# Sixteen routing steps of a mixture-of-experts layer: fifteen of them moved into the causal attention

## The chip, the cores and the metric

One core of one Trainium2 chip. The metric is the device time of one launch in microseconds, the median of several runs. The engines are PE (TensorE, matmul), DVE (VectorE), ACT (ScalarE), POOL (GpSimd) and SP (SyncE, which here only issues DMAs).

## What is computed

The input x is 16 batches of 512 tokens of 128 numbers, float32. Two layers stand behind each other:

```
x = x + layernorm(attention_a(layernorm(x)))      # 16 heads of 8, latent k and v, decayed scores
n = layernorm(x)
h = n + attention_f(rmsnorm(n, g1))               # 16 heads of 8, rotary, causal
r = rmsnorm(h, g2)
logits = r @ w_router                             # 8 experts
topw, topi = top_k(softmax(logits), 2);  topw = topw / sum(topw)
y = h + sum over the two chosen experts of topw * (silu(r @ wg) * (r @ wu)) @ wd
x = x + layernorm(y)
```

The routing is the part from `r` to the two experts and weights of each token. It also needs, for each expert, the place of the token among those that chose the same expert, counted over all tokens before it, and the rows of 132 floats (the normalised token, its weight, its name) written to that place of a table in DRAM.

## The kernel before

The program has three stages: an attention program that handles the 16 batches of the decayed attention and then the 16 of the causal one, a fallback behind a branch that is not taken, and an experts program.

**Attention program.** Each engine runs a stream of bodies (`run_stream`), one for each batch and kind, and one at either end. A body has four groups (`g` 0 to 3, one of four heads each), and a group 16 units (`u` 0 to 15: 4 heads by 4 tiles of 128 queries). In every unit PE makes a 128x512 score tile for the maxima of this batch (`score_for_max`, L447) and one for the softmax (`score_minus_max`, L470); DVE takes the row maxima (L742); ACT takes the exponential (L615); after every fourth unit POOL masks four diagonal blocks (`mask`, L868), and PE sums values over them (`sum_values`, L488) five units later. The softmax half of a batch runs two groups behind its maxima, so groups 0 and 1 of a body finish the batch before. At fixed units stand the other steps: the preparation of the next batch (normalising in group 0; x is transposed and multiplied by the weights for queries and keys in groups 1 and 2) and the end of the last one (the output projection at unit 2 of group 3, the sum `y` at unit 3 on DVE, L727). All these steps pass through one PSUM tensor, `bank`, in the order of PE's program (`take_bank`).

The keys of the next batch end in a chain that crosses four engines and the DMA queue: in group 2 DVE writes the rotated part at unit 2 (L815), POOL adds it at unit 3 (L928, signals `scaled_ready`), ACT rounds the sum at unit 7 (L642), DVE takes the rest at unit 8 (L821), ACT rounds that at unit 9 (L646), POOL makes the third part at unit 10 (L934, signals `part2_ready`), SP stores the parts (L339), and reads them back into `near` (L344). Unit 0 of the next body waits on PE for `near_loaded`. At the start of every group POOL first splits the 64 maxima into three parts (`split_maxima`, L879 to L888).

**Experts program.** SP loads all of h (L1114, L1119) and the constants. Then for each batch n: `moments` (DVE), `root` (POOL), `normalise` (DVE) and a scaled copy (ACT), four transposes and the router's product (`read_in`, PE), the exponentials (ACT), `choose`, `weigh` and `aim` (DVE), `count` (PE, matmuls with an upper triangle and with ones), and eight indirect DMAs of 128 rows (`scatter`, POOL, L1547). A batch's scatters have to land before the batch after the next can overwrite the same `picked` tiles. After the last batch DVE builds the table of tiles, SP writes eight fillers behind the experts' regions (L1127), and 39 tiles of 512 rows run through the experts. At the end a loop over the 16 batches adds the returned rows to h (`sum_up`, DVE, L1491 and L1495), takes their moments (L1510, L1515), makes the root on POOL (L1576, L1580), a shift on DVE (L1501), normalises on ACT (L1289) and adds the first layer's result on POOL (L1571, in `close`).

Nothing is scheduled by a tool: each engine's order is the order in which the loops above emit it.

```
def finishing(b, g, par, ka, kp):
    if g < 2:
        return (b - 1, g + 2, 1 - par, kp) if kp else None
    return (b, g - 2, par, ka) if ka else None
...
                    for u in range(UNITS):
                        if now and u % HEADS_PER_GROUP == HEADS_PER_GROUP - 1:
                            mask(now, u // HEADS_PER_GROUP)
...
SPLIT_AT = {DECAYED: [(1, 6), (1, 9), (2, 2), (2, 6)], CAUSAL: [(1, 12), (2, 7)]}
```

## Time and profile before

| what | value |
|---|---|
| runs shown | 2782.33, 2786.31 and 2788.38 us, median 2786.31 |
| profiled execution, own time | 2767.14 us |
| its span, first to last instruction | 2765.4 us |
| PE busy | 2046.2 us, 74% of the span |
| DVE, ACT, POOL busy | 66%, 56%, 45% |
| granted TensorE clock, mean | 0.888 of full |
| decayed attention | up to about 1170 us |
| causal attention | about 1170 to 2057 us |
| routing | 2064 to 2383 us |
| 39 expert tiles | 2383 to 2679 us |
| last loop over the batches | 2679 to 2765 us |

A busy share is a mean over five stages with different limits, so a stage's cost is read from its own stretch. Times in the rows below are microseconds from the span's start.

### The profile page before, as it was taken

Reading aid. Unit: us, or ns where it says so; the run is one execution under the profiler, and the core shown is the slowest. Engines: PE = TensorE matmul, PEld = TensorE weight load, DVE = VectorE, ACT = ScalarE, POOL = GpSimd, SP = SyncE. Lnnn points to the kernel's source line nnn. Section 1 sums busy time; section 2 is a strip of 40 time slices with the busy share of each in tenths; the row PEclk is TensorE's granted clock in tenths of the full one; section 3 lists DMA queues with packets and bytes.
Section 4 is the critical chain, followed back from the end, with each engine's and each line's share of the span. In section 5 each row is a group of like instructions: output and inputs, shape, how many; then the busy total and the mean of one; then the engine's idle time right before and its main releaser. Section 6 shows DMA issues by size and latency. Waiting matters only on the chain. (4 is left out here: it accounts for less than half of the span.)

```text
span 2765.4 us, 60471 instructions
## 1 busy us (share of the span) xinstructions
PE 2046.2 (74%) x15467; PEld 879.2 (32%) x15467; DVE 1815.1 (66%) x6236; ACT 1539.5 (56%) x2969; POOL 1234.3 (45%) x2050
## 2 busy tenths in 40 slices
PE   2888888888888888898889888888861111599960
PEld 1233222222222222322222222222221111488850
DVE  3788878787878777676667667666623332466656
ACT  1687777777777777765556556555631111244423
POOL 1354545454545454443334333333314555455556
PEclk9999999999999999998999989998975555799985
DMA  4334444443444444243233423342214000332224
GB/s 117 97 106 111 110 103 113 107 122 99 115 106 106 107 105 105 69 93 75 66 75 87 83 63 70 83 96 63 63 28 168 29 28 30 105 114 89 76 72 141
DMA packets 246413, 248.53 MB, mean 90 GB/s; under 512 B 21750, under 2 KB 216136, under 8 KB 245896
## 3 DMA queue, kind: packets, MB, share of 16 engines
q1 hardware_dynamic: 236968, 225.80, 32.2%
q0 software_dynamic: 9088, 18.89, 2.1%
q8 instruction: 111, 1.82, 0.3%
q14 instruction: 246, 2.02, 0.2%
HBM read 130.95 MB, written 115.20 MB: 89 GB/s over the span
## 5 line engine op out<-in xcount | busy, mean ns | idle before, releaser
L615 ACT ACTIVATE probs<-score_b 128x640 f32<-128x640 f32 (+4 forms) x2048 | 1117.4, 569 | 617.3 <-PE score_b L470 337.6
L742 DVE CUSTOM_DVE_ANT_0 junk<-score_a,decay 128x512 bf16<-128x512 f32 x1024 | 683.1, 686 | 225.9 <-PE score_a L447 213.5
L447 PE MATMUL score_a<-near 48*128 48x512 bf16 x1552 | 602.5, 401 | 228.9 <-DVE maxima L742 156.1
L488 PE MATMUL heads_sum<-probs,values 128*9 128x256 f32 (+3 forms) x6144 | 538.1, 454 | 0.1
L470 PE MATMUL score_b<-near 51*128 51x512 bf16 x1024 | 378.2, 409 | 44.7 <-ACT probs L615 37.6
L447 PEld LDWEIGHTS score_a<-near 48*128 48x128 bf16 x1552 | 144.7, 94 | 768.9 <-DVE maxima L742 532.2
L742 DVE CUSTOM_DVE_ANT_0 junk<-score_a,causal 128x128 bf16<-128x128 f32 (+3 forms) x528 | 252.0, 487 | 171.2 <-PE score_a L447 144.5
L868 POOL TENSOR_SCALAR_AFFINE_SELECT probs<-probs 128x512 f32<-128x512 f32 x256 | 163.5, 639 | 414.6 <-ACT probs L615 414.2
L861 POOL TENSOR_SCALAR_AFFINE_SELECT probs<-probs 128x512 f32<-128x512 f32 x256 | 176.1, 688 | 366.8 <-ACT probs L615 366.7
L464 PE MATMUL score_b<-near 51*128 51x128 bf16 (+3 forms) x1024 | 305.4, 307 | 1.7 <-ACT probs L615 0.4
L466 PE MATMUL score_b<-far 51*128 51x512 bf16 (+3 forms) x1024 | 294.5, 302 | 0.0
L742 DVE CUSTOM_DVE_ANT_0 junk<-score_b,causal 128x128 bf16<-128x128 f32 x496 | 235.3, 487 | 87.5 <-PE score_b L447 84.7
L1562 POOL DMA_INDIRECT returned_rows<-y_out,rows x156 | 152.9, 980 | 148.8 <-DVE y_out L1466 111.4
L1547 POOL DMA_INDIRECT gathered_rows<-picked,target x128 | 129.0, 1008 | 134.0 <-issue 133.2
L488 PEld LDWEIGHTS heads_sum<-probs,values 128*9 128x9 f32 x6144 | 118.2, 90 | 221.0 <-issue 204.9
L1165 PE MATMUL turn_ps<-eye,picked 128*128 128x128 f32 x64 | 17.8, 434 | 228.3 <-DVE picked L1329 228.3
L742 DVE DVE_READ_ACCUMULATOR2_ANT maxima<- 128x1 f32 x2048 | 168.6, 82 | 0.0
L447 PE MATMUL score_b<-near 48*128 48x512 bf16 x496 | 164.3, 402 | 1.6 <-DVE maxima L742 1.1
L863 POOL TENSOR_SCALAR_AFFINE_SELECT probs<-probs 128x512 f32<-128x512 f32 x256 | 163.4, 638 | 0.0
L1282 ACT ACTIVATE gated<-gate_ps 128x512 f32<-128x512 f32 x117 | 69.7, 595 | 156.7 <-PE gate_ps L1206 155.3
L470 PEld LDWEIGHTS score_b<-near 51*128 51x128 bf16 x1024 | 81.6, 94 | 183.3 <-ACT probs L615 157.1
L934 POOL TENSOR_TENSOR parts<-scaled,parts 128x512 bf16<-128x512 f32 x96 | 111.1, 1157 | 51.2 <-ACT parts L646 51.1
(200 smaller groups left out, 3098.9 us busy)
## 6 DMA issues: line engine op xcount, KB each, us to landing
near<-split_terms SPq DMA_DIRECT2D x128, 384.0 KB, 7.9
split_terms<-parts SPq DMA_DIRECT2D x96, 384.0 KB, 3.1
split_terms<-parts SPq DMA_DIRECT2D x96, 256.0 KB, 3.1
far<-split_terms SPq DMA_DIRECT2D x256, 96.0 KB, 2.5
split_terms<-parts SPq DMA_DIRECT2D x96, 128.0 KB, 3.3
rows<-gathered_rows SPq DMA_DIRECT2D x39, 264.0 KB, 2.7
x_in<-in_x SPq DMA_DIRECT2D x32, 256.0 KB, 3.2
rows<-returned_rows SPq DMA_DIRECT2D x32, 256.0 KB, 3.4
```

Of the source, the lines that this page charges most:

```text
L447: nc.tensor.matmul(ps[:, 0:keys], head_rows(par, Q_UP, h, TERM_ROWS)[:, P * qt:P * (qt + 1)], head_rows(par, K_DOWN, h, TERM_ROWS)[:, 0:ke ...
L464: nc.tensor.matmul(ps[:, SEQ - cut:SEQ], head_rows(par, K_DOWN, h, ROWS)[:, keys], head_rows(par, Q_UP, h, ROWS)[:, 0:cut], start=True, st ...
L466: nc.tensor.matmul(ps[:, SEQ:2 * SEQ - P * kt], head_rows(par, K_UP, h, ROWS)[:, keys], head_rows(par, Q_DOWN, h, ROWS)[:, P * kt:SEQ], st ...
L470: nc.tensor.matmul(ps[:, SEQ:2 * SEQ], head_rows(par, K_DOWN, h, ROWS)[:, keys], head_rows(par, Q_UP, h, ROWS)[:, :], start=True, stop=True)\
L488: last = nc.tensor.matmul(heads_sum[32 * j:32 * j + HD + 1, first:end], values[par][:, kt, HEADS_PER_GROUP * g + j, :], probs[:, slot, at: ...
L615: nc.scalar.activation(probs[:, u, 0:wide], score_b[u % 2][:, first:first + wide], ACT.Exp).then_inc(b_exped, 1)
L742: nc.vector.tensor_tensor_reduce(out=junk[:, u % 4, 0:keys], in0=ps[:, 0:keys], in1=table, scale=1.0, scalar=NEG, op0=op, op1=ALU.max, acc ...
L861: nc.gpsimd.affine_select(out=low, in_=low, compare_op=ALU.is_ge, fill=0.0, base=0, pattern=[[0, HEADS_PER_GROUP], [-1, P]], channel_multi ...
L863: nc.gpsimd.affine_select(out=high, in_=high, compare_op=ALU.is_ge, fill=0.0, base=-1, pattern=[[0, HEADS_PER_GROUP], [1, P]], channel_mul ...
L868: nc.gpsimd.affine_select(out=diag, in_=diag, compare_op=ALU.is_ge, fill=0.0, base=0, pattern=[[0, HEADS_PER_GROUP], [1, P]], channel_mult ...
L1547: nc.gpsimd.indirect_dma_start(t["gathered"], bass.IndirectOffsetOnAxis(ap=target[n % 2][:, k, c:c + 1], axis=0), picked[n % 2][k][:, c, : ...
L1562: nc.gpsimd.indirect_dma_start(t["returned"], bass.IndirectOffsetOnAxis(ap=rows[i % 8][:, c, TOKEN_AT:TOKEN_AT + 1].bitcast(U32), axis=0), ...
```

## The change

Fifteen of the sixteen batches are routed inside the causal attention, and the experts program routes only the last.

- The moments of `y` of batch m are taken by DVE in group 3 of the body in which `y` is made (units 7 to 11), the root by POOL at unit 12. In the body after that, PE transposes the normalised tokens at unit 8 of group 0 and makes the logits at unit 12; ACT copies and scales at units 4, 6 and 8 and takes the exponentials at unit 15. DVE chooses, weighs and aims at units 0 to 15 of group 1 and 0 and 1 of group 2, with PE's count at unit 12 of group 1. All of PE's steps go through `bank`.
- POOL issues the batch's eight scatters in the third group (`g == 2`), two behind each mask, ahead of whatever else stands at that unit. The first pair also writes the tokens' names.
- The constants for it are loaded at the start: 6 more DMAs. The causal stream has two more bodies written out and one turn fewer of its loop of two bodies.
- The experts program loads only the last batch of h first, then the constants, the parameters of the experts and the spare fillers; the other 15 batches of h are loaded between the tiles' rows. Its routing is one batch long.
- In the last loop, DVE's shift of batch n - 1 now stands behind the moments of batch n, not ahead of them.

```diff
@@ attention_program, PE
+                        if routed(b, kp):
+                            c = b - 2 - decayed
+                            if (g, u) == (0, 8):
+                                take_bank(ht_taken, c + 1)
+                                pe.wait_ge(picked0, c + 1)
+                                for qt in range(QT):
+                                    last = nc.tensor.transpose(bank[:, P * qt:P * (qt + 1)], picked[par][0][:, qt, 0:D],
+                                                               ident[:, :])
...
+                            if (g, u) == (0, 12):
...
+                            if (g, u) == (1, 12):
+                                take_bank(numbered, 4 * c + 2)
@@ ACT
+                            if (g, u) in ((0, 4), (0, 6)):
...
+                            if (g, u) == (0, 8):
+                                act.wait_ge(ht_made, c + 1)
...
+                            if (g, u) == (0, 15):
+                                act.wait_ge(e_in_ready, c + 1)
@@ DVE
+                        if kp == CAUSAL and ka:
+                            mean_square_of_result(q - decayed, g, u)
+                        if routed(b, kp):
+                            route_tokens(b - 2 - decayed, par, g, u)
@@ POOL
+            def scatter(c, par, m):
+                k, qt = divmod(m, QT)
+                if m == 0:
+                    for other in range(PICKS):
+                        wait_apart(pool, pool_passed, renamed, c)
+                        last = nc.gpsimd.tensor_copy(picked[par][other][:, :, TOKEN_AT].bitcast(U32), names[:, other, :])
+                    last.then_inc(named, 1)
+                    wait_apart(pool, pool_passed, scattered[1 - par], 64 * (c + par))
+                    pool.sem_inc(picked_free, 1)
+                    wait_apart(pool, pool_passed, named, c + 1)
+                    nc.gpsimd.tensor_scalar(names[:, :, :], names[:, :, :], float(SEQ), None, ALU.add).then_inc(renamed, 1)
+                    wait_apart(pool, pool_passed, targets_ready, c + 1)
+                    wait_apart(pool, pool_passed, picked0, c + 1)
+                    wait_apart(pool, pool_passed, picked1, c + 1)
+                nc.gpsimd.indirect_dma_start(
...
                         if now and u % HEADS_PER_GROUP == HEADS_PER_GROUP - 1:
                             mask(now, u // HEADS_PER_GROUP)
+                        if routed(b, kp) and g == 2 and u % 4 == 3:
+                            scatter(b - 2 - decayed, par, u // 2 - 1)
+                            scatter(b - 2 - decayed, par, u // 2)
...
+            wait_apart(pool, pool_passed, scattered[0], 16 * PICKS * QT * (BATCH // 2))
+            wait_apart(pool, pool_passed, scattered[1], 16 * PICKS * QT * (BATCH // 2 - 1))
@@ run_stream
-            if first == 0:
-                body(1, 1, kind, kind, kind)
-                body(2, 0, kind, kind, kind)
-                first = 2
+            if first == 0 or kind == CAUSAL:
+                body(first + 1, 1, kind, kind, kind)
+                body(first + 2, 0, kind, kind, kind)
+                first += 2
@@ experts_program, DVE
-            for n in range(BATCH):
-                exponents(n)
-                if n + 2 < BATCH:
-                    moments(n + 2)
-                choose(n)
-                if n + 1 < BATCH:
-                    normalise(n + 1)
-                weigh(n)
-                aim(n)
+            moments(BATCH - 1)
+            normalise(BATCH - 1)
+            exponents(BATCH - 1)
+            choose(BATCH - 1)
+            weigh(BATCH - 1)
+            aim(BATCH - 1)
...
             for n in range(BATCH):
                 sum_up(n)
-                if n > 0:
-                    shift(n - 1)
                 dve.wait_ge(second_added, n + 1)
...
-                wait(dve, out_shift, n - 1)
+                wait(dve, out_rstd, n - 1)
                 for c in range(QT):
                     last = nc.vector.bn_aggr(mom2[n % 2][:, c, :], bn2[n % 2][:, c, :])
                 last.then_inc(out_moments, 1)
+                if n > 0:
+                    shift(n - 1)
```

POOL's order at the start of group 2 of a causal body, before: the split of the maxima ends, then come the first mask, the sum for the keys (`scaled`, L928), the second mask, the third part of the keys (`parts`, L934) and two masks.

```order
L888 TENSOR_TENSOR max_parts<-minus_max,max_parts 128x8x2 [waits max_chain]
L868 AFFINE_SELECT probs<-probs 128x4x128 [waits b_exped]
L928 TENSOR_TENSOR scaled<-scaled 128x512 [waits krot_taken]
L868 AFFINE_SELECT probs<-probs 128x4x128 [waits b_exped]
L934 TENSOR_TENSOR parts<-scaled,parts 128x512 [waits part1_ready]
L868 AFFINE_SELECT probs<-probs 128x4x128 [waits b_exped] x2
```

The same place of a routed body after the change (`att_names` and `att_picked` are the tokens' names and rows, `att_target` their places in the table).

```order
L1117 TENSOR_TENSOR max_parts<-minus_max,max_parts 128x8x2 [waits max_chain]
L1097 AFFINE_SELECT probs<-probs 128x4x128 [waits b_exped]
L1126 CAST att_picked_0<-att_names 128x4
L1126 CAST att_picked_1<-att_names 128x4
L1131 TENSOR_SCALAR att_names<-att_names 128x8 [waits att_named]
L1135 DMA gathered_rows<-att_picked_0,att_target 73216x132 [waits att_picked1,att_picked0,att_targets_ready]
L1135 DMA gathered_rows<-att_picked_0,att_target 73216x132
L1191 TENSOR_TENSOR scaled<-scaled 128x512 [waits krot_taken]
L1097 AFFINE_SELECT probs<-probs 128x4x128 [waits b_exped]
L1135 DMA gathered_rows<-att_picked_0,att_target 73216x132 x2
L1197 TENSOR_TENSOR parts<-scaled,parts 128x512 [waits part1_ready]
L1097 AFFINE_SELECT probs<-probs 128x4x128 [waits b_exped]
```

Three small operations and two scatters now stand ahead of the sum for the keys, and two more scatters ahead of their third part; the other four follow the last two masks.

DVE's order in one turn of the last loop, before.

```order
L1491 TENSOR_TENSOR acc<-h_all,rows 128x512
L1495 TENSOR_TENSOR acc<-acc,rows 128x512
L1501 SCALAR_TENSOR_TENSOR out_shift<-out_moments,out_rstd 128x4
L1510 BN_STATS out_bn<-acc 128x6 x4
L1515 BN_AGGR out_moments<-out_bn 128x2 x4
```

And after the change.

```order
L1725 TENSOR_TENSOR acc<-h_all,rows 128x512
L1729 TENSOR_TENSOR acc<-acc,rows 128x512
L1742 BN_STATS out_bn<-acc 128x6 x4
L1747 BN_AGGR out_moments<-out_bn 128x2 x4
L1735 SCALAR_TENSOR_TENSOR out_shift<-out_moments,out_rstd 128x4
```

The shift moved behind the moments, so the moments of a batch no longer stand behind POOL's root of the batch before.

## Rows read from the trace of the kernel before

**Rows 1.** Busy time by stretch, the routing stage: engines (x instructions), PEclk, DMA share, GB/s.
```profile
2200.00:2300.00 100.00, 19.03 (x152) 16.51 (x152) 37.48 (x185) 11.76 (x32) 53.25 (x58) 0.50 0.09 29
```
**Rows 2.** First and last start of the 128 scatters of the routing.
```profile
L1547 POOL DMA_INDIRECT gathered_rows<-picked,target x128: 967/974/1234, 2091.2 to 2374.7; - x128
```
**Rows 3.** Timeline, routing: start, duration, engine, line, operation.
```profile
2064.13 0.36 SPq L1114 DMA_DIRECT2D h_all<-kept_h  x1
...
2080.47 0.23 ACT L1259 ACTIVATE e<-e_in 128x32 f32<-128x32 f32 x1 [2.42 <-DVE e_in L1341]
...
2095.49 0.97 POOL L1547 DMA_INDIRECT gathered_rows<-picked,target  x1 [0.30 <-issue]
...
2351.45 0.23 ACT L1259 ACTIVATE e<-e_in 128x32 f32<-128x32 f32 x1 [3.67 <-DVE e_in L1341]
...
2361.92 10.01 SPq L1127 DMA_DIRECT2D gathered_rows<-in_filler  x8
...
2377.84 8.06 SPq L1134 DMA_DIRECT2D rows<-gathered_rows  x8
...
2383.35 1.65 PE L1206 MATMUL gate_ps<-h_parts,w_parts 128*128 128x512 f32 x3 [1.56 <-DVE h_parts L1458]
```
**Rows 4.** DMA issues: count, KB each, median us to landing.
```profile
gathered_rows<-in_filler SPq DMA_DIRECT2D x8, 264.0 KB, 3.6
```
**Rows 5.** Busy time by stretch, groups 0 to 3 of causal bodies, then 0 and 1.
```profile
1752.10:1771.60 19.50, 15.52 (x91) 4.16 (x91) 10.64 (x49) 8.45 (x20) 5.76 (x14) 0.74 0.08 24
...
1787.20:1797.90 10.70, 9.99 (x77) 3.13 (x73) 8.70 (x34) 8.19 (x20) 5.96 (x12) 1.00 0.40 143
1797.90:1810.30 12.40, 10.24 (x78) 4.24 (x76) 8.21 (x33) 7.15 (x18) 3.62 (x10) 1.00 0.97 147
1810.30:1826.20 15.90, 14.79 (x91) 4.12 (x91) 10.47 (x48) 8.47 (x20) 5.78 (x13) 0.79 0.08 24
1826.20:1841.80 15.60, 13.50 (x80) 3.79 (x81) 11.01 (x45) 9.18 (x22) 5.95 (x11) 1.00 0.12 35
```
**Rows 6.** Timeline, the keys' chain in one causal body.
```profile
1789.12 0.64 POOL L868 TENSOR_SCALAR_AFFINE_SELECT probs<-probs 128x512 f32<-128x512 f32 x1
1789.72 1.27 POOL L928 TENSOR_TENSOR scaled<-scaled 128x512 f32<-128x512 f32 x1
...
1791.34 0.61 ACT L642 ACTIVATE parts<-scaled 128x512 bf16<-128x512 f32 x1
...
1793.62 1.16 POOL L934 TENSOR_TENSOR parts<-scaled,parts 128x512 bf16<-128x512 f32 x1 [1.39 <-ACT parts L646]
...
1798.77 1.87 SPq L344 DMA_DIRECT2D near<-split_terms  x4
...
1810.97 0.39 PE L447 MATMUL score_a<-near 48*128 48x512 bf16 x1 [2.20 <-DMA near<-split_terms]
```
**Rows 7.** Timeline, ACT at the loop's turn.
```profile
1755.63 0.60 ACT L615 ACTIVATE probs<-score_b 128x512 f32<-128x512 f32 x1 [4.27 <-issue]
```
**Rows 8.** Timeline: POOL's last mask of the attention, and one constant's DMA at the start.
```profile
3.59 0.43 SPq L312 DMA_DIRECT2D g<-in_g  x1
...
2048.15 0.64 POOL L868 TENSOR_SCALAR_AFFINE_SELECT probs<-probs 128x512 f32<-128x512 f32 x1 [2.97 <-ACT probs L615]
```
**Rows 9.** The last loop: duration ns min/median/max, first and last start, forms.
```profile
L1576 POOL TENSOR_SCALAR out_small<-out_moments x16: 229/575/576, 2685.3 to 2753.9; 128x4 f32<-128x4 f32 x16
L1580 POOL TENSOR_TENSOR out_rstd<-out_small,half x16: 1037/1450/1464, 2685.9 to 2754.2; 128x4 f32<-128x4 f32 x16
L1571 POOL TENSOR_TENSOR acc<-acc,x_all x16: 1255/1257/1263, 2690.9 to 2758.2; 128x512 f32<-128x512 f32 x16
L1501 DVE SCALAR_TENSOR_TENSOR out_shift<-out_moments,out_rstd x16: 162/1220/1222, 2687.4 to 2755.3; 128x4 f32<-128x4 f32 x16
```
**Rows 10.** The last loop by line: busy us, mean ns of one, idle before.
```profile
L1495 DVE TENSOR_TENSOR acc<-acc,rows 128x512 f32<-128x512 f32 x16 | 11.1, 691 | 0.8 <-DMA rows<-returned_rows 0.3
```
**Rows 11.** Scatters of the expert tiles, POOL.
```profile
L1562 POOL DMA_INDIRECT returned_rows<-y_out,rows x139: 970/974/1087, 2399.8 to 2648.8; - x139
```

More of the change, by code:

```diff
@@ L63 @@
 PREP_CHAIN = {DECAYED: 2, CAUSAL: 3}
+TOKENS = BATCH * SEQ
+PICKS = 2
+TILE = SEQ
+TILES = (PICKS * TOKENS - EXPERTS) // TILE + EXPERTS
+REGION = TOKENS + TILE
+UNUSED = EXPERTS * REGION
+SPARE = TILES - PICKS * TOKENS // TILE
+FILL = (EXPERTS + SPARE) * TILE
+WEIGHT_AT, TOKEN_AT, ROW = D, D + 1, D + 4
+PARAMS = 2 * HIDDEN + HC * D
+ROUTE = 10
 def max_tile(u):
@@ L288, in attention_program, with routed @@
         y_stored = sem("y_stored")
+        route_setup = sem("route_setup")
+        h_stats, squared = sem("att_prep_dve"), sem("att_squared")
+        mean_ready, rooted = sem("att_mean_ready"), sem("att_rooted")
+        picked0, picked1, picked_free = sem("att_picked0"), sem("att_picked1"), sem("picked_free")
+        ht_made, ht_taken = sem("att_ht_made"), sem("att_ht_taken")
+        logits_made, e_in_ready, e_ready = sem("att_logits_made"), sem("att_e_in_ready"), sem("att_e_ready")
+        route, chosen_ready, counted = sem("att_route"), sem("att_chosen_ready"), sem("att_counted")
+        weighed, targets_ready, numbered = sem("att_weighed"), sem("att_targets_ready"), sem("att_numbered")
+        named, renamed = sem("att_named"), sem("att_renamed")
+        scattered = [sem(f"att_scattered{i}") for i in range(2)]
+        logits = bank[:, 0:QT * EXPERTS].rearrange("p (t e) -> p t e", t=QT)
+        place_ps, total_ps = logits, bank[:, QT * EXPERTS:(QT + 1) * EXPERTS]
+        def routed(b, kp):
+            return kp == CAUSAL and not (isinstance(b, int) and b - 2 < decayed)
         block = ctx.enter_context(nc.Block())
@@ L297, in attention_program @@
                   (shrink, t["shrink" if decayed else "sines"]),
-                  (decay, t["decay"]), (causal, t["causal"])]
+                  (decay, t["decay"]), (causal, t["causal"]),
+                  (router, t["w_router"]), (g2, t["g2"].rearrange("(d a) -> d a", a=1)), (earlier, t["earlier"]),
+                  (region_at, t["region_at"])]
+        ROUTE_CONSTS = [(lower[:, :, :], t["lower"]), (names[:, :, :], t["first_names"])]
         wk_in, wv_in = xr[:, 0, :], xr[:, 1, :]
@@ L703, in _, with set_up @@
                                                  ALU.is_lt))
+            def set_up(n, ins):
+                ins.then_inc(route_setup, 1)
+                dve.wait_ge(route_setup, n)
+            set_up(1, nc.vector.memset(ones_bf[:, :], 1.0))
+            set_up(2, nc.vector.tensor_copy(earlier_bf[:, :], earlier[:, :]))
+            for i in range(2):
+                for k in range(PICKS):
+                    last = nc.vector.memset(picked[i][k][:, :, D:ROW], 0.0)
+            set_up(3, last)
@@ L1128, in _ @@
             sp.wait_ge(filled, 16 * (EXPERTS + 1))
-            for done in scattered:
-                sp.wait_ge(done, 16 * PICKS * QT * BATCH // 2)
+            sp.wait_ge(scattered, 16 * PICKS * QT * (BATCH // 2))
             for i in range(TILES):
@@ L1244, in read_in @@
                 act.wait_ge(rooted, n + 1)
-                act.wait_ge(h_loaded[n % 2], 16 * (n // 2 + 1))
-                wait(act, scattered[n % 2], 16 * PICKS * QT * (n // 2))
                 for c in range(QT):
-                    last = nc.scalar.activation(picked[n % 2][1][:, c, 0:D], h_all[:, n, c, :], ACT.Copy,
+                    last = nc.scalar.activation(picked[n % 2][1][:, c, 0:D], h_all[:, BATCH - 1, c, :], ACT.Copy,
                                                 scale=rms[n % 3][:, c:c + 1])
@@ L1253, in read_in @@
                 nc.scalar.activation(h_t[n % 2][:, :], turn_ps[:, :], ACT.Copy, scale=g2[:, 0:1]).then_inc(ht_taken, 1)
-            read_in(0)
-            for n in range(BATCH):
-                act.wait_ge(e_in_ready, n + 1)
-                wait(act, weighed, n)
-                nc.scalar.activation(e[:, :, :], e_in[:, :, :], ACT.Exp).then_inc(e_ready, 1)
-                if n + 1 < BATCH:
-                    read_in(n + 1)
+            read_in(BATCH - 1)
+            act.wait_ge(e_in_ready, BATCH)
+            nc.scalar.activation(e[:, :, :], e_in[:, :, :], ACT.Exp).then_inc(e_ready, 1)
             def upper(i):
@@ L1486, in _ @@
             give_back(LAST)
+            dve.wait_ge(rest_loaded, 16 * (BATCH - 1))
             def sum_up(n):
@@ L1522, in _ @@
             pool.wait_ge(half_ready, 1)
-            pool.wait_ge(ready, 4)
+            pool.wait_ge(ready, 3)
             def root(n):
@@ L1549, in scatter @@
                             picked[n % 2][k][:, c, :], None, bounds_check=UNUSED - 1, oob_is_err=False)\
-                          .then_inc(scattered[n % 2], 16)
-            root(0)
-            root(1)
-            for n in range(BATCH):
-                if n + 2 < BATCH:
-                    root(n + 2)
-                scatter(n)
+                          .then_inc(scattered, 16)
+            root(BATCH - 1)
+            scatter(BATCH - 1)
             for i in range(TILES):
```

254 lines of the change are left out of this document (200 added, 54 removed).

## The prediction

> **What bounds the kernel now.** I read the busy time by stretch first. In the routing stage no engine is busy: in 100 us PE works 19.0, DVE 37.5, ACT 11.8, POOL 53.3, at half the TensorE clock [rows 1]. The 128 scatters there run from 2091.2 to 2374.7 [rows 2], 283.5 us for 15.5 batches, 18.3 us a batch. A scatter takes 0.97 us and 0.30 of gap [rows 3], so eight fill 10.2 us; the rest is one scatter's landing and the chain behind it, which waits for the tiles to be free. The stage is a latency chain of 319.2 us, from 2064.13 to the first expert matmul at 2383.35 [rows 3].
>
> Next the causal attention. Its groups 0 to 3 take 15.9 (19.5 where the loop turns), 15.6, 10.7 and 12.4 us, 54.6 or 58.2 a body [rows 5]; the longer one has ACT idle for 4.27 us with nothing to wait for, at the loop's turn [rows 7]. PE is busy for 10.0 of 10.7 us in group 2, DVE for 11.0 of 15.6 in group 1 [rows 5]. The timeline shows what ends a body: PE's first score of the next one waited 2.20 us for `near` [rows 6]. So the keys' chain sets the length of a body from group 2 on, and it has no slack. Within it POOL's sum for the keys starts at 1789.72, the moment the mask ahead of it is over (1789.12 and 0.64): POOL itself is what that chain waits for [rows 6].
>
> **The routing stage.** For one batch the chain is: start to exponentials 16.3 us (2064.13 to 2080.47), exponentials to the first filler 10.5 (2351.45 to 2361.92, as in the last batch now), eight fillers 10.0 [rows 3] and about 3.1 until the last has landed (3.6 less its own issue) [rows 4], tile load to first expert matmul 5.5 (2377.84 to 2383.35) [rows 3]. Sum 45.4. The one batch's scatters, 10.2 us beside the tables and the fillers, are done first, and so are the parameters, which are issued some 20 us earlier than before. If the fillers waited for nothing, 35 would be left; if DMAs of parameters and fillers got in each other's way, 55. Gain 319.2 - 45.4 = **273.8 us**.
>
> **The keys' chain in a routed body.** 13 bodies route a batch and also prepare the next one. In each, POOL now does three small operations and two scatters between the mask and the sum for the keys. A small POOL operation takes 0.23 us alone [rows 9], three and their handovers some 1.3; two scatters take 2.54, the first up to 0.26 more (1234 against 974 ns) [rows 2]. That is 4.1 us on a chain without slack. Between the sum's end (1791.0) and the third part (1793.62) POOL had 2.6 us for one mask [rows 6]; mask and two scatters need 3.2, 0.6 more. ACT waits at its unit 7 for the sum, with its exponentials behind it, and PE stops with it: the masks and sums of group 2 move along and cost nothing of their own. The last four scatters fall into the time in which `near` is loaded, with the DMA engines 97% busy [rows 5]; a scatter's 128 rows of 528 bytes are 68 KB, four of them 0.27 MB beside the 1.8 MB that 147 GB/s move in that stretch. I take 1.2 us. Chain: 5.9 us. Bounds 4 (nothing but POOL's order) and 8 (the split of the maxima, behind the last two scatters, makes PE late in group 3 as well).
>
> **Groups 0 and 1.** By rows 1 a batch's routing is 3.5 us of PE at half clock, 2.2 of ACT, 6.9 of DVE. PE's and ACT's parts stand in group 0, where each waits for the other by turns, and the transposes, the scaled copy and the next user of `bank` follow each other within two units: I take 3. Of DVE's part the order puts two thirds, 4.5 us, into group 1, whose 4.6 idle us [rows 5] it would fill to the last; PE's use of `bank` at unit 14 waits for DVE's unit 13. I take 2.6. Bounds: 1, if idle time takes nearly all of it, and 12.6, all three added. DVE's moments in group 3 and POOL's root there are hidden behind the wait for `near`.
>
> So a body costs 5.9 + 5.6 = 11.5 us, 13 of them **149.5**. The last two bodies prepare no keys. The one before the last costs 6. In the last, POOL's final mask ends at 2048.8 [rows 8]; then the small operations, eight scatters and the landing (3.1 from the last one's start, 2374.7 to 2377.84 [rows 2, 3]) end at 2062.1, and the program's end waits for it. Nothing, as 2062.1 lies ahead of 2064.13, up to the whole 10.2: I take 3, and 3 for its groups. **12** in all. One turn of the loop less saves 19.5 - 15.9 = **3.6** [rows 5].
>
> **Start and last loop.** Six more DMAs of 0.43 us of issue [rows 8] stand ahead of the first load of x: **2.6**, at least 0. In the last loop a turn takes 4.5 us (2690.9 to 2758.2 in 15 turns); the shift takes 0.16 us alone and 1.22 beside POOL's addition of 1.26, the root 1.04 alone and 1.45 beside DVE [rows 9]. So POOL's operations and DVE's of two operands from SBUF run one after the other, and a turn can't fall below 0.23 + 1.04 + 1.26 on POOL [rows 9] plus two additions of 0.69 [rows 10] and the shift of 0.16: 4.07. The moments now run beside POOL, so I take this floor: 15 x 0.45 = **7** gained; 0 at the least. The Trainium skill (SBUF — State Buffer, SBUF: two separate sides) calls the two engines' shared ports an exclusive lock, held for a whole instruction. By that rule, the trace agrees; without it POOL alone would be the floor, and the turn 1.5 us shorter.
>
> **Sum.** 2767.1 - 273.8 + 149.5 + 12 - 3.6 + 2.6 - 7 = 2646.8 us for the profiled execution, 120.3 less than its own 2767.1. That execution lies 19 us below the median of the runs shown, 2786.3, so the forecast for the median is **2666 us**. A difference of 0.2%, 5.6 us, is about what can be told from none.
>
> **Rivals.**
> *The causal stage takes it in cheaply* (0.20). A body costs 5.5 us: 4.5 of chain, and 1 because PE stands before `near` anyway and starts the next body at full clock. For it: DVE, ACT and POOL are idle for a third or more of a body. Against: group 0 has its idle time in PE's waits for ACT, and ACT gets more. 13 x 6 = 78 us less: 2588.
> *Two chains add up* (0.16). A body costs 18: groups 0 and 1 pay nearly all of the 12.6, as `bank` serves three more users in a fixed order, and the longer stops lower the clock for longer; group 0, behind the wait for `near`, runs at 0.79 of the clock now, the others at 1.00 [rows 5]. 13 x 6.5 = 84 more: 2750. The Trainium skill (TensorE: Matmul & The Clock Gate, Part 1) says that a monitor halves the clock of an idle PE; the drop behind the 2.20 us wait agrees.
> *The scatters starve* (0.03), the other side. If a scatter cannot be issued while DVE works on SBUF, each waits for a DVE operation or two, 0.69 each [rows 10]. At 1.38 more for each of 120 scatters, on a chain without slack, 166 us are added: 2832, slower than before; it decides from 1.0 us each. Against it: 974 ns in the median and 1234 at most while DVE routes [rows 2], 1087 at most beside the expert tiles [rows 11]. The Trainium skill (SBUF — State Buffer, A bandwidth-pool intuition that's wrong) gives 620 ns alone and 3100 beside a DVE copy of its two-port mode; by it, as an estimate, every second scatter so met would bring this case about, and no row here shows one.
> *It does not do what it says* (0.01). The order shows eight scatters in each of the bodies and eight in the experts program; what is left is a wait that makes the streams run apart, at 2786.
>
> **How the numbers follow.** 0.60 for the forecast, whose own range is 2621 to 2711 (a body at 8 to 15 us). The cheap case reaches below it, the sum of chains above: with half of each, the range is **2590 to 2730**. Faster by over 0.2%: 0.96, within 0.2%: 0.01, slower: 0.03.
>
> **What would show it.** First expert matmul some 45 us after the experts program's first load. Bodies of 64 to 72 us. POOL's sum for the keys some 4 us after the mask ahead of it, ACT idle before its rounding at unit 7 for about as long, PE idle at unit 0 for `near` still 1 to 4 us. Group 1 with DVE busy for 90% or more. Scatters at 0.97 us. A turn of the last loop at 4.1 us. The prediction is wrong if bodies without a wait for `near` are as long, if scatters take 2 us, or if the first tile waits for DMAs of parameters.

## The result and the profile after

The change takes the kernel from 2784.3 us (2761.4 to 2788.4) to **2745.3 us** (2730.0 to 2751.5), a ratio of 0.988 (0.985 to 0.991). Forecast were 2666 and a range of 2590 to 2730: the sign was right, the gain is a third of the one forecast. The profiled execution has a span of 2740.5 us against 2765.4.

Stage by stage, from the traces (starts of the same instructions in both):

| stretch | before, us | after, us | difference | forecast |
|---|---|---|---|---|
| start to the first load of x | 17.1 | 19.6 | +2.5 | +2.6 |
| first attention, first to 31st load of x | 1078.0 | 1090.2 | +12.2 | 0 |
| from there to the first `y` of the causal attention | 141.8 | 139.9 | -1.9 | 0 |
| 13 bodies that route and prepare | 729.5 | 963.5 | +234.0 | +145.9 |
| the last two and the program's end | 97.7 | 119.7 | +22.0 | +12 |
| routing stage, to the first expert matmul | 319.2 | 45.2 | -274.0 | -273.8 |
| expert tiles and last loop | 382.1 | 362.4 | -19.7 | -7 |

The routing stage fits to 0.3 us [rows 3]. What follows is the timeline of the change around it: SP's queue and PE.

```profile
2332.93 0.36 SPq L1366 DMA_DIRECT2D h_all<-kept_h  x1
...
2359.59 9.53 SPq L1376 DMA_DIRECT2D gathered_rows<-in_filler  x8
2372.81 8.06 SPq L1382 DMA_DIRECT2D rows<-gathered_rows  x8
...
2378.08 1.65 PE L1453 MATMUL gate_ps<-h_parts,w_parts 128*128 128x512 f32 x3 [1.56 <-DVE h_parts L1690]
```

The bodies do not fit: 74.1 us in the mean instead of 56.1, 18.0 more (with the 3.6 us of the saved loop turn put back, 18.3). Busy time by stretch, cut where PE begins the first sum over values of a group (its unit 8, so a row runs from unit 8 of one group to unit 8 of the next): first the kernel before, then the change. The columns are stretch, length, busy time of PE, weight loads, DVE, ACT and POOL with their instructions, granted clock, DMA share, GB/s.

```profile
1790.99:1802.88 11.89, 11.20 (x85) 4.15 (x84) 9.13 (x37) 8.78 (x23) 4.73 (x11) 1.00 0.47 116
1802.88:1817.69 14.81, 12.53 (x81) 4.07 (x80) 9.02 (x43) 8.04 (x21) 5.47 (x12) 0.83 0.67 104
1817.69:1833.06 15.37, 13.08 (x82) 3.70 (x81) 10.07 (x43) 8.21 (x20) 4.52 (x11) 0.94 0.07 19
1833.06:1845.56 12.50, 11.68 (x78) 3.36 (x76) 10.15 (x39) 7.96 (x20) 6.56 (x11) 1.00 0.25 85
```

```profile
1977.30:1994.97 17.67, 13.64 (x86) 4.82 (x85) 9.15 (x37) 8.91 (x22) 13.39 (x18) 0.79 0.49 120
1994.97:2009.97 15.00, 13.54 (x86) 4.79 (x85) 10.73 (x53) 9.04 (x24) 7.73 (x14) 0.84 0.51 91
2009.97:2030.60 20.63, 17.15 (x90) 5.40 (x88) 12.78 (x53) 8.81 (x21) 4.30 (x10) 0.75 0.05 14
2030.60:2052.01 21.41, 18.47 (x93) 4.52 (x91) 12.34 (x50) 8.32 (x20) 6.97 (x14) 0.58 0.14 50
```

The last row of each is the plainest: from group 1 to group 2, 12.50 us became 21.41. PE's instructions went from 78 to 93, small ones for the most part (the counts are 128x8), but its busy time from 11.68 to 18.47, as the granted clock fell from 1.00, the 2.4 GHz level throughout, to 0.58, most of it at the 1.2 GHz level. What PE waited for in two bodies, in us for both together, times and longest: the two longest waits of the kernel before, then the five of the change.

```profile
PE score_b L470 <- ACT probs L615: 5.3, 11, 1.6
PE score_a L447 <- DMA near<-split_terms: 4.5, 2, 2.3
```

```profile
PE bank L580 <- POOL max_parts L1117: 6.3, 2, 3.2
PE bank L613 <- DVE expert_base L916: 3.7, 2, 1.9
PE score_b L537 <- ACT probs L709: 3.6, 7, 1.7
PE bank L652 <- DVE o L1015: 2.7, 2, 1.3
PE bank L660 <- DVE o L1015: 2.2, 2, 1.1
```

Four of the change's five are new (the third is not), and all four stand ahead of a PE step that goes through `bank`. The wait for `near`, which ended every body before [rows 6], is gone in 12 of the 13 bodies (the first still has 2.31 us). The longest wait of the change is this one on POOL, in the timeline of the change:

```profile
1987.58 0.66 POOL L1097 TENSOR_SCALAR_AFFINE_SELECT probs<-probs 128x512 f32<-128x512 f32 x1
1988.41 0.99 POOL L1135 DMA_INDIRECT gathered_rows<-att_picked,att_target  x1 [0.17 <-issue]
1989.70 0.97 POOL L1135 DMA_INDIRECT gathered_rows<-att_picked,att_target  x1 [0.30 <-issue]
1990.69 0.30 POOL L1108 TENSOR_SCALAR minus_max<-maxima 128x16 f32<-128x16 f32 x1
...
1992.41 0.22 POOL L1117 TENSOR_TENSOR max_parts<-minus_max,max_parts 128x16 bf16<-128x16 f32 x1 [0.18 <-POOL max_parts L1115]
```

The last two scatters of group 2 stand between its last mask and the split of the maxima, and PE's transposes of these at unit 6 of group 3 wait 3.16 us. The first two reach PE through ACT, which waits for the keys' sum before it goes on with its exponentials:

```profile
1979.86 0.63 ACT L755 ACTIVATE parts<-scaled 128x512 bf16<-128x512 f32 x1 [2.31 <-POOL scaled L1191]
```

And this is one of the small steps that hold `bank`, PE's product for the keys at unit 14 of group 1 and DVE ahead of it:

```profile
2039.62 2.08 PE L613 MATMUL bank<-x_t,wk_f 128*128 128x512 f32 x2 [1.85 <-DVE expert_base L916]
```

```profile
2037.94 0.69 DVE L967 CUSTOM_DVE_ANT_0 junk<-score_a,causal 128x512 bf16<-128x512 f32 x1 [1.15 <-PE score_a L514]
2038.56 0.08 DVE L967 DVE_READ_ACCUMULATOR2_ANT maxima<- 128x1 f32 x1
2038.56 0.69 DVE L1046 TENSOR_TENSOR scaled<-scaled,parts 128x512 f32<-128x512 f32 x1
2039.16 0.18 DVE L909 TENSOR_TENSOR att_place<-bank,expert_base 128x32 f32<-128x32 f32 x1
2039.27 0.23 DVE L914 TENSOR_TENSOR att_picked<-att_share,att_total 128x4 f32<-128x4 f32 x2
2039.41 0.15 DVE L916 TENSOR_TENSOR expert_base<-expert_base,bank 128x8 f32<-128x8 f32 x1
```

DVE's three steps on the counts last 0.4 us. But in its order they stand behind the maxima of unit 13, for which DVE waits for PE (1.15 us), and behind a subtraction of 0.69; and PE, one unit on, waits for DVE. Two engines that share one tile in a fixed order wait for each other by turns.

### The profile page after: what moved, and what is told of

Read it like the earlier page. It is cut to its first block and busy times, and to the rows that moved or that the text cites. A ratio compares the mean times of both kernels' runs of the same rounds, so it can differ in the third digit from the quotient of the medians.

```text
span 2740.5 us, 59972 instructions
## 1 busy us (share of the span) xinstructions
PE 2179.8 (80%) x15467; PEld 895.0 (33%) x15467; DVE 1805.8 (66%) x6242; ACT 1536.7 (56%) x2969; POOL 1242.2 (45%) x2065
## 5 line engine op out<-in xcount | busy, mean ns | idle before, releaser
L514 PE MATMUL score_a<-near 48*128 48x512 bf16 x1552 | 638.7, 425 | 201.4 <-DVE maxima L967 154.4
L555 PE MATMUL heads_sum<-probs,values 128*9 128x256 f32 (+3 forms) x6144 | 593.1, 493 | 0.5 <-POOL probs L1097 0.5
L537 PE MATMUL score_b<-near 51*128 51x512 bf16 x1024 | 432.8, 469 | 40.0 <-ACT probs L709 33.4
L555 PEld LDWEIGHTS heads_sum<-probs,values 128*9 128x9 f32 x6144 | 119.7, 91 | 238.9 <-issue 221.5
L514 PE MATMUL score_b<-near 48*128 48x512 bf16 x496 | 188.1, 460 | 0.4 <-DVE maxima L967 0.4
L1523 ACT ACTIVATE gated<-gate_ps 128x512 f32<-128x512 f32 x117 | 69.6, 595 | 156.3 <-PE gate_ps L1453 155.2
L1135 POOL DMA_INDIRECT gathered_rows<-att_picked,att_target x120 | 125.9, 1050 | 39.5 <-issue 39.2
L1465 PEld LDWEIGHTS down_ps<-w_down,hidden 128*128 128x128 f32 x936 | 110.3, 192 | 3.0
```

Of the source, the lines that this page charges most:

```text
L514: nc.tensor.matmul(ps[:, 0:keys], head_rows(par, Q_UP, h, TERM_ROWS)[:, P * qt:P * (qt + 1)], head_rows(par, K_DOWN, h, TERM_ROWS)[:, 0:ke ...
L537: nc.tensor.matmul(ps[:, SEQ:2 * SEQ], head_rows(par, K_DOWN, h, ROWS)[:, keys], head_rows(par, Q_UP, h, ROWS)[:, :], start=True, stop=True)\
L555: last = nc.tensor.matmul(heads_sum[32 * j:32 * j + HD + 1, first:end], values[par][:, kt, HEADS_PER_GROUP * g + j, :], probs[:, slot, at: ...
L1465: last = nc.tensor.matmul(down_ps[i % 2][:, s, :], hidden[i % 2][:, c, P * s:P * (s + 1)], w[:, c, :], start=(c == 0), stop=(c == HC - 1))
```

## The experiments

Fifteen further kernels were run; the table has eleven of them, and the other four are told behind it. The body in the table is the mean of 13, from the first to the fourteenth addition of `y` on DVE in the profiled execution. PE's busy time, its idle time (its stops of over 0.15 us) and the clock are of two bodies in the middle, from the ninth to the eleventh of these additions, per body. The expectations speak of these bodies, which take 75.1 us in the change. The ratio is to the kernel before in the same job. The two kernels without a time leave out the experts; they, before_setup and own_late_pad were run once each.

| kernel | body, us | PE busy | PE idle | clock | median, us | ratio (95%) |
|---|---|---|---|---|---|---|
| before | 56.1 | 48.7 | 7.0 | 0.92 | 2784.3 | 1 |
| the change | 74.1 | 62.4 | 12.4 | 0.73 | 2745.3 | 0.988 (0.985 to 0.991) |
| late_scatters | 69.4 | 56.1 | 11.3 | 0.82 | 2673.3 | 0.961 (0.957 to 0.965) |
| bank_first | 74.4 | 62.4 | 12.5 | 0.73 | 2735.1 | 0.984 (0.980 to 0.988) |
| no_scatters | 69.6 | 59.8 | 10.8 | 0.76 | (cut short) | |
| no_choice | 59.9 | 52.6 | 7.9 | 0.87 | (cut short) | |
| own_bank | 62.6 | 54.0 | 7.7 | 0.89 | 2583.6 | 0.932 (0.929 to 0.934) |
| own_bank_late | 59.1 | 52.3 | 6.5 | 0.90 | 2545.7 | 0.918 (0.916 to 0.920) |
| own_maxima | 58.4 | 51.7 | 5.6 | 0.91 | 2531.6 | 0.913 (0.911 to 0.916) |
| before_ring3 | 58.3 | 52.2 | 7.4 | 0.86 | 2808.8 | 1.013 (1.011 to 1.015) |
| before_fill | 56.0 | 50.1 | 5.7 | 0.95 | 2773.2 | 0.997 (0.995 to 0.999) |
| after_fill | 73.1 | 62.7 | 10.1 | 0.75 | 2731.1 | 0.981 (0.979 to 0.983) |
| own_fill | 58.0 | 52.2 | 5.1 | 0.93 | 2535.8 | 0.912 (0.909 to 0.915) |

**Scatters or choice.** Theory A, from the trace of the change: POOL's order sets the body, by the scatters. Theory B: the routing's passes through `bank` do. The first kernel moves the scatters, on POOL alone:

```
-  if routed(b, kp) and g == 2 and u % 4 == 3:
-      scatter(b - 2 - decayed, par, u // 2 - 1)
-      scatter(b - 2 - decayed, par, u // 2)
+  if routed(b, kp) and (g, u) in ((2, 11), (3, 3), (3, 7), (3, 11)):
+      m = 2 * (((g, u) != (2, 11)) * ((u + 1) // 4))
+      scatter(b - 2 - decayed, par, m)
+      scatter(b - 2 - decayed, par, m + 1)
```

> The eight scatters stand two behind the masks at units 11 of group 2 and 3, 7 and 11 of group 3, so none is ahead of the keys' sum, their third part or the split of the maxima. Theory A (POOL's order sets it: ACT's wait of 2.3 us for the keys' sum and PE's 3.2 us for the split maxima, and the half clock that follows each): a routed body falls from 75.1 us to 64 to 68, 13 bodies give back 90 to 140, 2605 to 2655 us. Theory B (the routing's passes through bank in groups 0 and 1 set it): the body stays at 71 or more, the time at 2690 or more.

The body fell to 69.4 and the time by 72 us, just outside either window: the wait for the split maxima fell from 3.15 to 0.85 us a body, ACT's for the keys' sum (2.30) to nothing, but the other waits for `bank` stayed, and PE's wait for `near` came back (1.3 us a body in the mean). So POOL's order is 4.7 us of the 18, not most of it.

bank_first swaps two of DVE's steps at unit 13, which was to free `bank` a little sooner.

```
+  dve.wait_ge(numbered, 4 * c + 1)
+  nc.vector.tensor_tensor(base[:, :], base[:, :], total_ps, ALU.add).then_inc(numbered, 1)
   dve.wait_ge(route, k + 9)
   for j in range(PICKS):
       nc.vector.tensor_tensor(picked[par][j][:, :, WEIGHT_AT], share[:, j, :], total[:, :], ALU.mult)
-  dve.wait_ge(numbered, 4 * c + 1)
-  nc.vector.tensor_tensor(base[:, :], base[:, :], total_ps, ALU.add).then_inc(numbered, 1)
```

> At unit 13 of group 1 DVE adds the totals to the base before it writes the two weights, so bank is free two small operations (some 0.3 to 0.5 us) sooner. Theory B: PE's wait of 1.85 us ahead of the keys' product falls to about 1.4 and a body by 0.5 us or, with the clock, by up to 1.5: 2725 to 2740. Theory A: no change that can be told, 2745 within 6.

The time, 2735.1, lies in theory B's window, but its interval overlaps that of the change, and what was to bring it did not: PE's wait ahead of the keys' product was 1.84 us, 1.85 in the change, and the body 74.4. The trace says why: from the start of `att_place` to the end of `expert_base` DVE takes 0.39 us here and 0.40 in the change, so the swap frees `bank` 0.01 us sooner and decides nothing between the theories. That the wait is DVE's arrival at these steps is read from the rows above.

no_scatters leaves the 120 scatters out of the attention, no_choice the transposes, logits, counts, exponentials and all of DVE's choosing and aiming (the moments, the roots and the scaled tokens stay). Both replace the experts by a copy of `h`, so only their bodies are read.

```
-  nc.gpsimd.indirect_dma_start(t["gathered"], ..., picked[par][k][:, qt, :], ...).then_inc(scattered[par], 16)
```

> The attention's 120 scatters are left out, and the experts program is replaced by a copy of h to the output; read is the routed body alone. Theory A: 62 to 66 us a body instead of 75.1, no wait of PE for the split maxima. Theory B: 71 or more.

```
-  if routed(b, kp):            # PE: (0, 8), (0, 12), (1, 12); ACT: (0, 8), (0, 15)
-      ...
+  if (g, u) == (2, 1):         # DVE, in place of (0, 13) to (2, 1)
+      dve.wait_ge(renamed, c)
+      nc.vector.tensor_copy(target[par][:, :, :], names[:, :, :]).then_inc(targets_ready, 1)
```

> The scatters stand where the change has them, but PE's transposes, logits and counts, ACT's scaled copy and exponentials, and DVE's choosing, weighing and aiming are left out (fixed targets from the tokens' names); the experts program is replaced by a copy of h. Theory A: the body stays at 68 us or more, with PE's wait of 3 us for the split maxima. Theory B: it falls to 64 or less.

Without scatters the body is 69.6, above theory A's window (62 to 66) and below theory B's (71 or more); without the choice it is 59.9, in theory B's window. Neither theory's prices held, but the order is plain: against the kernel before, the scatters cost 3.8 us by themselves (with the moments, the roots and the scaled tokens, which no_choice keeps) and 4.5 on top of the rest, and the routing without its scatters costs 13.5. The waits of the first, over two bodies:

```profile
PE bank L613 <- DVE expert_base L916: 3.7, 2, 1.9
PE score_b L537 <- ACT probs L709: 3.7, 7, 2.0
PE score_a L514 <- DMA near<-split_terms: 3.2, 2, 2.0
PE bank L652 <- DVE o L1015: 2.7, 2, 1.3
PE bank L660 <- DVE o L1015: 2.2, 2, 1.1
```

**A tile of its own.** The attention program's PSUM tiles (two `score_a`, two double `score_b`, `heads_sum` and `bank`) all have users, but the causal bodies use the first halves of `score_b` only for the scores of the maxima, in a ring of four with `score_a`. own_bank makes it a ring of three and gives the fourth tile to the routing.

```
+  if kp == CAUSAL:                                             # a_bank
+      i = UNITS * g + u
+      if i == 4 * UNITS - 1:
+          return score_a[1], 2
+      return (score_a + [score_b[0][:, 0:SEQ]])[i % 3], 2 if i == 1 else 3
-  logits = bank[:, 0:QT * EXPERTS]...
+  own = score_b[1][:, 0:SEQ]
+  logits = own[:, 0:QT * EXPERTS]...
-  take_bank(ht_taken, c + 1)                                   # PE, (0, 8); likewise (0, 12), (1, 12)
+  wait(pe, numbered, 4 * (c - 1) + 2)
```

> The change with one difference: in the causal bodies the scores for the maxima use three PSUM tiles in turn instead of four, and the fourth serves the routing's transposes, logits and counts, which no longer pass through bank. The scatters stand as in the change. Theory B (stops of PE for bank, 4.3 us a body, and the half clock behind them are the larger part): PE's waits of 1.86, 1.34 and 1.09 us fall by half or more, the body to 66 to 70 us, the time to 2650 to 2690. Theory C (it is the routing's work itself, or three score tiles are too few): the body stays at 73 or more, 2715 or more.

The waits that stood on L652, L660 and L613 are gone, and the gain is beyond what either theory gave: 62.6 us a body, **2583.6 us**, 162 less than the change. PE's longest wait is now the one for ACT's exponentials, 4.2 us a body.

> The same with the scatters placed late (behind the masks at unit 11 of group 2 and 3, 7, 11 of group 3), where the body was 69.1 us with bank shared. Theory B: 60 to 64 us a body, the time 2560 to 2620. Theory C: 67 or more, 2650 or more.

With the scatters late as well: 59.1 us a body, 2545.7 us, below theory B's windows. In time the late scatters give 38 us here and 72 with a shared `bank`, in the body 3.5 and 4.7: the two faults made each other worse. (Times of different jobs are compared; the kernel before took 2776 to 2784 in them.) The waits of this kernel, two bodies:

```profile
PE score_b L543 <- ACT probs L714: 3.2, 7, 1.7
PE bank L586 <- DVE scaled L1032: 1.9, 2, 0.9
PE bank L615 <- ACT max_t L724: 1.7, 2, 0.9
PE bank L586 <- POOL max_parts L1122: 1.5, 2, 0.8
```

The second and third are for the transposes of the split maxima; own_maxima sends these through the new tile too.

```
+  if ka == CAUSAL and kp == CAUSAL:                            # PE, unit 6
+      wait(pe, maxt_taken, s)
+      ...
+      turned = own_bf
+  else:
+      take_bank(maxt_taken, s + 1)
+      turned = bank_bf
```

> The kernel with its own tile and late scatters, where in the causal bodies the transposes of the split maxima go through that tile as well, so bank has four users fewer a body. Theory B: PE's waits of 0.94 and 0.86 us (for DVE's product ahead of the maxima's transposes, and for ACT's copy of them ahead of the next product) go, a body falls by 1 to 2.5 us from 59.2, the time to 2510 to 2535. Rival (PE only waits elsewhere): 2546 within 6.

2531.6 us, inside the window, though the body fell by 0.7 only, less than the 1 to 2.5 expected: in place of the two waits there is one of 0.9 ahead of the tokens' transposes. It is the lowest median of all kernels, 0.913 of before. A routed body costs 2.3 us more there than a body of the kernel before, about what the ring of three costs by itself (before_ring3, below). The ring of three is not free, as the kernel before with it alone shows:

> The kernel before with the scores for the maxima in three PSUM tiles instead of four in the causal bodies; nothing is routed there. It prices what the own tile costs by itself. If four tiles are needed, PE waits for DVE's maxima more and the body goes from 56.3 to 57 to 60 us, the time up by 10 to 50 us, so that the own tile's gain for the routing is larger than its net 160 us; if three do, no change within 6 us. A gain of over 10 us would mean that part of those 160 us has nothing to do with the routing.

The body goes to 58.3, the time up by 33 us, as expected if four tiles are needed. So nothing suggests that any of the tile's 162 us net came from the ring.

**The clock by itself.** In each row of the table PE's busy and idle time add up to about the body. From the change to own_maxima, with the same 692 instructions of PE in two bodies, idle time falls by 6.8 us and busy time by 10.7: the same work at 0.91 of the clock instead of 0.73. Whether the half clock behind a stop is itself the cost was tried by filling a stop with useless matmuls, which takes no wait of the kernel's own away. In before_fill they bring a small one: PE waits 0.67 us for ACT ahead of the first.

```
+  if (g, u) == (0, 0) and ka == CAUSAL and kp == CAUSAL:       # before_fill
+      pe.wait_ge(v_taken, b + 1)
+      for _ in range(2):
+          nc.tensor.matmul(bank[:, :], ident[:, :], x_t[:, :], start=True, stop=True)
```

> The kernel before with two useless matmuls (128x128 by 128x512, float32, some 2.2 us together at the full clock) ahead of PE's wait for near at the start of every causal body; what they write is overwritten. Theory F (TensorE's clock falls behind a stop, and the half clock costs more than the stop): the granted clock of group 0 rises from 0.79 to over 0.9 and a body gets shorter by 1 to 4 us although PE does more, the whole by 15 to 50 us. Rival (the stop alone costs): the matmuls only fill the wait or delay the start, no change or slower by up to 15 us.

after_fill has the same two behind `take_bank` of the maxima's transposes in group 3, own_fill one into `own` at (0, 0).

> The change with two such matmuls ahead of PE's wait for the split maxima in group 3 (3.15 us in each routed body, behind the last scatters). Theory F: group 3 no longer starts at half clock and the body falls from 75.1 by 1 to 4 us. Rival: 75 or more.

> The fastest kernel so far (own tile, late scatters, maxima through that tile; 2532 us) with one such matmul ahead of the wait for near, 1.25 us in a body. Theory F: 5 to 25 us less, 2507 to 2527. Rival: 2532 or more.

In before_fill the row from unit 8 of group 3 to unit 8 of group 0, 0.83 before, is at the full clock:

```profile
1808.82:1822.60 13.78, 12.58 (x85) 4.41 (x85) 8.99 (x43) 7.70 (x21) 4.76 (x12) 1.00 0.64 111
1822.60:1837.80 15.20, 12.90 (x82) 3.70 (x81) 9.89 (x43) 8.34 (x21) 5.15 (x11) 0.95 0.07 20
1837.80:1850.98 13.18, 12.48 (x78) 3.37 (x77) 10.16 (x39) 7.96 (x20) 6.56 (x11) 0.93 0.23 80
```

It is 1.0 us shorter, but 0.7 are lost again in the third row, where the clock is 0.93 and was 1.00, and the body is shorter by 0.2 only: 0.997 (0.995 to 0.999), 7 us where theory F expected 15 to 50. after_fill takes 1.0 us off a body (2731 against 2745), at the low end of the 1 to 4 expected and in time no clearer than bank_first's 2735; own_fill nothing that can be told, where theory F expected 5 to 25. So theory F is right that the clock falls behind a stop and comes back when it is filled, and wrong in the price: filling one stop is worth 1 us or less. The 10.7 us of slower work are measured; that they go with the row of stops as a whole is argued from this, and no run sets the clock apart from the waits.

**Start, first attention, last loop.** The 12 us of the first attention were not forecast, as nothing is changed there. The trace has DVE idle for nothing that it shows, once at each turn of that loop:

```profile
387.95 0.69 DVE L967 CUSTOM_DVE_ANT_0 junk<-score_a,decay 128x512 bf16<-128x512 f32 x1 [5.18 <-issue]
```

There are five such, of 4.5 to 5.2 us; before has none, and only PE's stops of 3.6 to 4.0 us, which both have. Is it the longer program?

```
-  if first == 0:
-      body(1, 1, kind, kind, kind)
-      body(2, 0, kind, kind, kind)
-      first = 2
+  if first == 0 or kind == CAUSAL:
+      body(first + 1, 1, kind, kind, kind)
+      body(first + 2, 0, kind, kind, kind)
+      first += 2
```

> The kernel before with two of the causal bodies taken out of their loop, as the change has them; nothing else. Theory D (DVE's stop of 4.5 to 5.2 us at each turn of the loop over the first attention's batches comes with the layout of the longer program): DVE stops there in this one too, and that attention takes 1088 to 1096 us from the first to the 31st load of x instead of 1078: slower than before by 5 to 10 us in all, as one turn of the causal loop is saved. Rival (it comes from the routing code): 1078 as before, the whole faster by some 3.6 us.

No stops, 1082.1 us; 0.996 (0.994 to 0.998), by the medians 13 us for one causal loop turn less: the rival was right in kind, with more than its 3.6. Theory D fell. Next, seven tiny instructions in DVE's set-up, as many as the change adds:

```
+  padding = sem("padding")
+  for n in range(7):           # own_late_pad: 25, behind the change's own seven
+      nc.vector.memset(junk[:, 0, 0:8], 0.0).then_inc(padding, 1)
+      dve.wait_ge(padding, n + 1)
```

> The kernel before with seven more tiny instructions in DVE's set-up, ahead of its stream, as the change has seven there. Theory E (the stop of DVE at the turn of the first attention's loop comes from where its loop lies in the program, moved by the set-up): stops of 3.5 to 5.5 us with nothing to wait for at five turns, the 31st load of x 1088 us or more after the first. Rival (something else of the change, such as DVE's longer causal bodies): no such stops, 1078 to 1084.

> The kernel with its own tile and late scatters, and 25 more tiny instructions in DVE's set-up (32 with the change's seven). Theory E: the stops at the turns go or change their size, and the first attention takes less than 1085 us. Rival: five stops of 3.5 to 5.5 us as before, 1088 to 1096.

With seven more, the kernel before has the stops, and 1089.0 us. Waits on DVE between 380 and 950 us of before_setup:

```profile
DVE junk L747 <- PE score_a L447: 94.6, 158, 1.8
DVE junk L747 <- issue: 26.3, 10, 5.2
```

With 32 they are gone, but the first attention took 1092.4 all the same, with DVE waiting for PE instead (117.0 us for 164 times). So the stops come and go with the number of small instructions ahead of DVE's loop, though theory E's time of under 1085 us missed. That the loop's place in the program is what counts is argued, and it is not shown that the stops are what the 12 us consist of. In the profiled executions the five kernels without the seven instructions took 1078 to 1087 us (with no such stop over 2.6), the eleven with them 1089 to 1096, and what joins these two facts stays open.

Last, the order of the last loop alone, in the kernel before:

```
   sum_up(n)
-  if n > 0:
-      shift(n - 1)
   ...                          # the moments of n
   last.then_inc(out_moments, 1)
+  if n > 0:
+      shift(n - 1)
```

> The kernel before with the order of the last loop alone changed, the shift behind the moments. A turn falls from 4.5 to about 3.4 us as in the change, 15 turns give 17 us, the whole is faster by 15 to 19 us. Rival (the forecast's floor): 4.07 a turn, 7 us.

The roots start at 2690.1 to 2738.0, 3.20 us a turn, and the time falls by 26 us, 0.991 (0.989 to 0.994): more than the 15 to 19 expected. This part of the change would be worth having by itself.

## Why the prediction was wrong

- **The routing stage** was right: 45.4 forecast, 45.2 measured, and so was the start (2.6 and 2.5). Reading the chain of the last batch in the trace [rows 3] gave it.
- **The routed body** is the step that failed: 11.5 us, measured 18.0, and most of the miss is the term for groups 0 and 1 (next item). The other term, the chain on POOL, was 5.9, and the scatters cost 3.8 to 4.7 in the mean body. The delay was read rightly: the sum for the keys starts 4.55 us after the start of the mask ahead of it (1974.00 to 1978.55), 3.95 more than before (0.60 [rows 6]), and 4.1 were forecast. Its path was not. The forecast had it end in PE's wait for `near`, still 1 to 4 us, and called itself wrong if bodies without that wait are as long. They are longer, and the wait is gone: the cost reaches PE earlier, by ACT's wait for the sum (2.3 us) and by the split of the maxima behind the last two scatters (3.15 us of PE's idle time), which only the bound of 8 named. That the size was near is in part luck.
- **Groups 0 and 1** were put at 5.6 with a bound of 12.6; the routing without its scatters costs 13.5, above the bound, and a tile of its own takes 11.5 of the 18.0 away. Two things were missing. PE's steps were priced by their own length, while each also has PE wait for an engine that holds `bank` (1.85, 1.34, 1.09 us), although it was said that the transposes, the copy and the next user follow each other. DVE's work was not what filled group 1: it is busy for 12.3 to 12.8 of some 21 us in the last two rows of the change, not for 90% or more. And the sum had no term for the clock at all. By the rows PE's extra work is 3.0 us a body at an equal clock (51.7 in own_maxima, 48.7 before); the other 10.7 of PE's longer busy time are the same matmuls at 0.73 instead of 0.91. The forecast took lower clock only as part of a rival.
- **The rival "two chains add up"**, with 18 us a body and 2750 us, is what happened, and own_bank bears out its reason, `bank`. It had a chance of 0.16, and the range was cut at 2730, with half of it. The profile spoke for it: group 0 at 0.79 of the clock behind a single stop of 2.20 us [rows 5, 6], and four more stops were being added. The Trainium skill (TensorE: Matmul & The Clock Gate, Part 1) says that the array is throttled by default and that activity releases it. By that, the four small waits had to be priced with what follows each; the 0.58 in the stretch with two of them agrees.
- **The last two bodies** were put at 12 and cost 22: 7.3 and 9.0 for the bodies, 5.7 for the scatters behind the last mask, of which 3 were forecast. (The forecast's 2062.1 leaves out the small operations that it names, some 1.3 us.)
- **The last loop** was put at 7 (4.49 less the floor is 0.42 a turn, not 0.45, so 6), with a floor of 4.07 a turn; it takes 3.35, and before_loop gives 26 us for it. That this miss is as large as that of the first attention, with the other sign, is luck. The floor assumed that no addition of DVE runs beside POOL's work. The kernel before shows one beside the root already, 0.55 us of it:

```profile
2703.31 0.69 DVE L1495 TENSOR_TENSOR acc<-acc,rows 128x512 f32<-128x512 f32 x1
2703.45 1.45 POOL L1580 TENSOR_TENSOR out_rstd<-out_small,half 128x4 f32<-128x4 f32 x1
```

  So does the change:

```profile
2704.18 1.36 POOL L1809 TENSOR_TENSOR out_rstd<-out_small,half 128x4 f32<-128x4 f32 x1
2704.80 0.69 DVE L1729 TENSOR_TENSOR acc<-acc,rows 128x512 f32<-128x512 f32 x1
2705.52 0.87 DVE L1742 BATCH_NORM_STATS2 out_bn<-acc 128x6 f32<-128x128 f32 x4
2705.69 1.26 POOL L1800 TENSOR_TENSOR acc<-acc,x_all 128x512 f32<-128x512 f32 x1
```

  DVE's addition takes its usual 0.69 with 0.69 of it inside the root's 1.36, and the root loses only 0.3 (1.04 alone [rows 9]). The Trainium skill (SBUF — State Buffer, SBUF: two separate sides) has the one that starts first exclude the other for the whole instruction, where DVE's reads two operands from SBUF and the GpSimd operation reads SBUF too. By that the addition would have come behind the root that began before it; here they overlap, and the measurement decides. POOL's addition of 1.26 does hold the shift up, as forecast [rows 9].
- **Scatters** took 966 to 1507 ns, 979 in the median, so "the scatters starve" was rightly small.
- **The first attention** cost 12 us where nothing was forecast; the cause stays open.

## What to carry to other kernels

Small steps that are put into a full pipeline cost by what they hold, not by their length: before adding a user to a tile that several engines pass through in a fixed order, look for another tile, even at a price (here a ring of three instead of four costs 33 us alone, and with the tile that it frees the kernel is 162 us faster). Put long POOL instructions behind the ones that others wait for, never between the last mask and the next group's split. And price each new stop of PE with the half clock that follows a row of them: compare its busy time for the same instructions, not only its idle time.

## What was not expected of the hardware

A handful of instructions ahead of a loop changes how its turns run: seven tiny ones in DVE's set-up brought five stops of 4 to 5 us at the turns of a loop that was not touched, and in another kernel, which had the seven and the stops, 25 more took them away. PE's granted clock was at 1.00 again where useless matmuls filled a stop of about 2 us, and 0.83 where it was left open.
